# The mean row of a graph layer: a two-column tile and zero-stride weights in place of a replicated tile

## The diff under test

The tile `mean_rep` (128 x 2 x 2 x 128) becomes `mean_col` (128 x 2 x 2). VectorE writes its high half as a copy of `f_sum` and its low half as a difference, two operations of two columns each, where it had written four of 128 columns. The blend matmul reads one column of the tile as its 128 weight columns, by a stride of zero; the number and the shapes of its matmuls stay.

```diff
--- before.py
+++ after.py
@@ -118,7 +118,7 @@
         h_sum = sb("h_sum", [P, NT], F32)
         row_used = sb("row_used", [P, NT], F32)
         f_sum = sb("f_sum", [P, KT], F32)
-        mean_rep = sb("mean_rep", [P, 2, KT, P], F16)
+        mean_col = sb("mean_col", [P, 2, KT], F16)
         maxima = sb("maxima", [P, HEADS, NT], F32)
         m_row = sb("m_row", [HEADS // 2 * NT, P], F16)
 
@@ -478,7 +478,7 @@
 
                 pe.wait_ge(mean_ready, f + 1)
                 wait(pe, m_free, m_blend(f))
-                split_mm(m_ps[:, 0:D], lambda a, i: mean_rep[:, a, i, :],
+                split_mm(m_ps[:, 0:D], lambda a, i: mean_col[:, a, i:i + 1].to_broadcast([P, P]),
                          lambda c, i: wc[:, c, i, :], KT).then_inc(m_full, 1)
 
             def maxima_step(f, p, g, j):
@@ -1056,15 +1056,10 @@
 
             def mean_parts(f):
 
-                for ft in range(KT):
-                    last = nc.vector.tensor_scalar(mean_rep[:, HI, ft, :], ones[:], f_sum[:, ft:ft + 1], None,
-                                                   ALU.mult)
-                last.then_inc(mean_hi, 1)
+                nc.vector.tensor_copy(mean_col[:, HI, :], f_sum[:]).then_inc(mean_hi, 1)
                 dve.wait_ge(mean_hi, f + 1)
-                for ft in range(KT):
-                    last = nc.vector.scalar_tensor_tensor(mean_rep[:, LO, ft, :], ones[:], f_sum[:, ft:ft + 1],
-                                                          mean_rep[:, HI, ft, :], ALU.mult, ALU.subtract)
-                last.then_inc(mean_ready, 1)
+                nc.vector.tensor_tensor(mean_col[:, LO, :], f_sum[:], mean_col[:, HI, :],
+                                        ALU.subtract).then_inc(mean_ready, 1)
 
             def add_blend(f, p):
 
```

## What the kernel has to compute

```python
# x: (16, 512, 256), adj: (16, 512, 512), nodemask: (16, 512)
h = relu(layernorm(x))
x = x + relu(adj @ h @ kernel) * row_mask            # layer 0
h = relu(layernorm(x))
q, k, v = heads(h @ W_qkv)                           # layer 1: 8 heads of 64
attn = softmax(where(m2, q @ k.T / 8, -big)) * 0.33
attn = attn + 0.33 * where(m2, adj, 0) + 0.33 * exp(-where(m2, adj, big))
x = x + (attn @ v) @ W_out + b_out
```

## Baseline

| | |
|---|---|
| time, median of 3 runs | 1446.2 us (1443.88 to 1449.42) |
| span of the profiled execution | 1448.7 us |
| mean granted TensorE clock | 0.951 |
| TensorE busy | 1278.8 us, 88% |
| VectorE busy | 1149.3 us, 79% |
| ScalarE busy | 823.2 us, 57% |
| GpSimd busy | 577.4 us, 40% |

### One profiled run, no edit

The page is one execution under the profiler, slowest core; times in us unless marked ns, Lnnn a source line. Parts: engine busy times, 40 slices in busy tenths (PEclk is TensorE's granted clock), DMA queues, the critical chain, the costliest instruction groups (busy, mean ns, idle before and its releaser), DMA issues.

```text
span 1448.7 us, 31558 instructions
## 1 busy us (share of the span) xinstructions
PE 1278.8 (88%) x11929; PEld 776.5 (54%) x11929; DVE 1149.3 (79%) x1869; ACT 823.2 (57%) x1259; POOL 577.4 (40%) x316
## 2 busy tenths in 40 slices
PE   5778979988999798997889979998899989989897
PEld 3235655545566364663546645565465646646565
DVE  6768887886878867788678887888689888878975
ACT  4356575654747456474565745756366564746644
POOL 2135263351634425344253443526236353433511
PEclk9889999999999889999999989999899999999999
DMA  4221404123050230502305023140412305032220
GB/s 147 65 52 36 127 2 114 48 67 97 2 147 16 67 96 2 147 16 67 96 2 147 16 70 93 38 125 2 104 59 67 96 1 147 16 81 81 53 67 16
DMA packets 93070, 97.48 MB, mean 67 GB/s; under 512 B 9570, under 2 KB 84450, under 8 KB 92898
## 3 DMA queue, kind: packets, MB, share of 16 engines
q1 hardware_dynamic: 92898, 95.21, 24.5%
HBM read 27.86 MB, written 8.40 MB: 25 GB/s over the span
## 4 chain that ended last, share of the span: by engine, by line
PE 37%; issue 29%; POOL 17%; DVE 9%; ACT 4%; DMA 2%; SPq 0%; POOLq 0%; ACTq 0%; DVEq 0%
PE f_ps L402 19%; POOL p_s L1389 10%; PE s_ps L494 4%; PE s_ps L515 3%; PE s_ps L517 2%; POOL h_s L1373 2%; PE o_ps L402 2%; ACT p_f L822 2%; PE o_ps L535 2%; PE o_ps L539 2%; PE o_ps L537 2%; POOL rstd L1369 2%; DVE mean_rep L1060 1%; POOL gT L1377 1%; POOL x L1384 1%
## 5 line engine op out<-in xcount | busy, mean ns | idle before, releaser
L1389 POOL TENSOR_TENSOR p_s<-p_f,p_s 128x1024 f16<-128x1024 f32 x168 | 364.9, 2176 | 582.3 <-ACT p_s L829 447.5
L1097 DVE TENSOR_REDUCE maxima<-s_ps 128x2 f32<-128x1024 f32 x256 | 307.1, 1217 | 51.4 <-PE s_ps L494 51.3
L822 ACT ACTIVATE p_f<-s_ps 128x1024 f32<-128x1024 f32 x256 | 259.6, 1020 | 83.9 <-PE s_ps L517 46.7
L402 PE MATMUL f_ps<-hT,wqkv 128*128 128x512 f16 x768 | 208.0, 424 | 67.0 <-DVE slab L1018 56.9
L535 PE MATMUL o_ps<-vh,p_s 128*128 128x65 f16 x2048 | 212.0, 196 | 22.6 <-issue 13.0
L539 PE MATMUL o_ps<-vh,p_s 128*128 128x65 f16 x2048 | 212.1, 196 | 9.4 <-issue 9.4
L535 PEld LDWEIGHTS o_ps<-vh,p_s 128*128 128x128 f16 x2048 | 190.8, 99 | 55.0 <-issue 38.3
L515 PE MATMUL s_ps<-qa,ka 128*128 128x512 f16 x512 | 200.5, 392 | 18.2 <-ACT p_f L822 11.8
L537 PE MATMUL o_ps<-vl,p_s 128*128 128x64 f16 x2048 | 211.9, 195 | 0.0
L829 ACT ACTIVATE p_s<-p_f 128x1024 f16<-128x1024 f32 x192 | 200.9, 1056 | 11.8 <-PE o_ps L539 5.2
L517 PE MATMUL s_ps<-qb,km 66*128 66x512 f16 x512 | 200.3, 391 | 0.0
(11 more groups left out here) (89 smaller groups left out, 2004.5 us busy)
## 6 DMA issues: line engine op xcount, KB each, us to landing
adj_sb<-in_adj SPq DMA_DIRECT2D x16, 1024.0 KB, 5.6
qa<-slab SPq DMA_DIRECT2D x128, 128.0 KB, 2.4
ka<-slab SPq DMA_DIRECT2D x128, 128.0 KB, 2.4
xin<-in_x SPq DMA_DIRECT2D x16, 512.0 KB, 3.9
km<-slab SPq DMA_DIRECT2D x64, 128.0 KB, 2.4
qm<-slab SPq DMA_DIRECT2D x64, 128.0 KB, 2.3
qb<-slab SPq DMA_DIRECT2D x64, 128.0 KB, 2.4
out<-x SPq DMA_DIRECT2D x16, 512.0 KB, 2.8
```

What stands on the lines that cost most here:

```text
L402: last = nc.tensor.matmul(dst, lhs(a, i), rhs(c, i), start=open_group and n == 0, stop=close_group and n == len(steps) - 1)
L822: nc.scalar.activation(p_f[:, half, :].rearrange("p (k n) -> p k n", k=2), s_ps[:, half], ACT.Exp, scale=DH ** -0.5).then_inc(s_free[half], 1)
L1097: nc.vector.reduce_max(maxima[:, 4 * g + j // 2, its], s_ps[:, j % 2], AX_X).then_inc(s_free[j % 2], 1)
L1389: nc.gpsimd.tensor_tensor(p_s[:, h % 2, half, LO, :], p_f[:, half, :], p_s[:, h % 2, half, HI, :], ALU.subtract).then_inc(p_lo[half], 1)
```

## Measured

Faster: a run takes 4.8% less time than it did.

The changed kernel takes 1375.6 us (median of four, 1371.7 to 1384.3) where the kernel before took 1445.5 us beside it: a ratio of 0.9519, 95% interval 0.9483 to 0.9554, so 4.8% faster. The profiled execution took 1377.7 us with a span of 1375.9 us; the granted TensorE clock rose from 0.951 to 0.972 on average.

The account below looks back on a forecast made before the run. The prediction took TensorE to be held by VectorE in most batches: 52 us of wait plus 28 us of matmul time give 80 us at most; about a fifth given back leaves 65 us, near 1380 us, range 1350 to 1415.

Parts of the forecast that it names:

- VectorE's four operations hold TensorE: Ahead of a query/key slab's first low half, mean_parts holds VectorE; TensorE idles 5.20 us, removing 4.7 eleven times gives 52 us.
- eleven full cases: TensorE's wait for the slab's bank totals 56.9 us in 15 places, of which some eleven are full ones.
- What would be left of that wait: At the slab, ScalarE's second high half at 748.48 us frees the bank by about 748.7, leaving TensorE about 0.5 us.
- the small operations still wait for GpSimd: The two two-column operations nearly lose their work but may each wait for GpSimd, ending at 745 to 748 us, not 752.6.
- the matmuls behind the wait get their time back: The twelve matmuls after the wait take 5.30 us against 2.75 before it; keeping the short time gives 28 us.
- zero-stride weights cost nothing: Six weight loads per batch read one column with a zero stride, assumed to cost what the dense ones did.
- the part given back: After the stretch, waits at slab copies, eight row maxima and GpSimd's low halves return about a fifth of 80 us, leaving 65.
- the forecast's strongest rival: Slab copies and row maxima set the pace, the wait reappears there: 1444 us; chance of within 0.5% put at 0.05.

## Looking back

### Why the prediction was right, and where a term was off

The kernel became 4.8% faster (1375.6 us against 1445.5) because VectorE comes sooner to the operation that frees TensorE's bank in front of the queries and keys of the second pair of heads. Before, four 128-column operations that make the mean's tile stood ahead of it and took 7.9 us in nine of the 16 batches. Most of that was spent waiting for GpSimd operations of 2.1 us to end: with GpSimd held back there and nothing else changed, the two that write the tile's low half took 0.35 us each instead of 2.3 (medians). After, two operations stand there and take 3.2 us. TensorE's wait for that bank fell from 56.9 to 6.3 us in total.

- **That VectorE's four operations hold TensorE: right.** The forecast put the wait at 5.2 us per full case and said that it would fall to about 0.5. It is 0.49 in the trace of after, and the total fell by 50.6 us where the forecast had 52. Its eleven full cases were nine of 5.2 us and three of 3.0.
- **What would be left of that wait: right in size, not in its reason.** The forecast had the bank come free soon after ScalarE delivers the second of the pair's two high halves, 3.5 us behind the pair's first matmul. The trace of after shows that the two-column difference sets it: in 13 batches the second pair starts 3.7 us behind the first and waits 0.49 us, but in two batches, where the two small operations took 0.35 and 2.50 us in all, it starts at 3.03 us without a wait, before that high half is done (3.53). That the two came out so close together was luck.
- **That the small operations still wait for GpSimd: right.** The forecast put their end 0.2 to 3.2 us behind the start. The copy of two columns takes 1.1 us and the difference 2.05, and both end with a GpSimd operation, though in a batch where they met none each took 0.16 us. This case's trace shows the wait in the ends of both engines' operations. The Trainium skill, on its page "SBUF — State Buffer" (section "SBUF: two separate sides"), says that a VectorE operation in a two-port mode, or with two SBUF inputs against a GpSimd operation that reads SBUF, and the GpSimd operation take one port pair by an exclusive lock, and that the one that comes second "fully blocks". By that rule a two-column operation waits as long as a wide one; the trace agrees, with 2.05 us for a difference of two columns and 2.24 us for one of 256, in the kernel that writes the full-width tile by two operations.
- **That the matmuls behind the wait get their time back: right.** The forecast counted 28 us for them, from their times alone. The clock is the cause: behind each full wait, 5.2 us without work on TensorE, twelve matmuls took 4.3 to 5.3 us at a granted clock down to 0.50, and in after 2.76 us at 1.00. The group of these matmuls fell by 25.5 us.
- **That zero-stride weights cost nothing, which the forecast assumed: right.** Loads took 97 to 98 ns with either form, and the stride alone left the time at 1.0033 of before (0.9975 to 1.0091).
- **The step that was off is the part given back.** The forecast took 80 us as the most and let a fifth, 15 us, be lost behind the stretch. In the two profiled executions 76.1 us were gained and the span fell by 72.8, so only 3 us were lost; the medians differ by 69.9. That put the forecast of 1380 us 4 us high.

That so little was given back is luck: it hangs on an order that the forecast did not look at. Later in each batch VectorE copies a 128x512 tile, `gT`. In the changed kernel this copy starts 0.15 us ahead of a GpSimd operation in 13 of the 15 batches behind the first and takes 0.42 us. In the other two, the two without the wait of 0.49 us, it starts 0.08 us behind one and takes 2.35 us.

That the gain was no certainty is shown by three kernels which removed the same wait and kept less. With the four wide operations moved behind the second pair the time was 0.9875 of before (0.9752 to 0.9999); with GpSimd held back it was 0.9768 (0.9675 to 0.9862); with four one-column operations in place of the two it was 0.9616 (0.9510 to 0.9723), an interval that overlaps that of the change's 0.9519. In all three the stretch from the first query matmul of a batch to the matmul that uses the mean's tile was within 0.4 us of the changed kernel's or shorter, and VectorE operations behind it met GpSimd instead: the copy of `gT` went to means of 670, 896 and 898 ns, from 507 in the changed kernel.

In these three also part of the wait reappears where the forecast's strongest rival put it, at VectorE's row maxima: there TensorE waits 14.6, 14.6 and 20.7 us in total, against 6.3 in the changed kernel and 4.1 before. For the change itself the rival, that the wait only moves there and leaves no gain, is wrong.

What was replicated was not the price in itself: the full-width tile with dense weights, written by two operations instead of four, ran at 0.9608 of before (0.9507 to 0.9710). Nor was it the number of operations alone, as the four one-column ones removed the wait too.

Open: the runs do not tell two wide operations from two narrow ones, or four one-column ones from either, since their intervals overlap; and which of the later collisions each of the lost microseconds belongs to was not separated.

### What to carry to other kernels

Where VectorE and GpSimd both work from SBUF, compare the ends of long VectorE operations with GpSimd's: an operation whose group has a minimum of 0.34 us and a median of 2.3 is waiting, though the profile counts it as busy. Count what has to wait one by one ahead of the operation that frees a bank, and bring that number down. Fewer wide operations (two for four, 0.9608 of the time) and four of one column each (0.9616) did it about as well here. Removing such a wait shifts all that follows against GpSimd's order, so look at which operation meets GpSimd next: here the removal of most or all of the same wait gave 1.3% to 4.8%.

### What the runs showed of the hardware that was not expected

- A VectorE copy of one column, float32 to float16, ran in 0.14 us in the middle of a GpSimd operation, while a copy of two columns took 1.1 us and ended with one. None of the runs shows why.
- Of two one-column differences with no wait between them the first took up to 0.87 us, until a GpSimd operation had ended, and the second passed right behind it in 0.15 us. Of two 128-column low parts, also with no wait between them, each waited for a GpSimd operation of its own (2.30 and 2.42 us in one batch). Which difference between the two kernels decides this was not separated.
- A start 0.08 us behind a GpSimd operation's turned a copy of 0.42 us into one of 2.35 us. Where the same copy started 0.15 us ahead of one, it kept its 0.42 us.
